# An eight-core LayerNorm, attention and gated-FFN kernel: another order of the first steps on four engines, one tensor for the gate and up weights, and a later load of the down weights

**Profiler page.** The page is one execution under the profiler, slowest core; times in us unless marked ns, Lnnn a source line. Parts: engine busy times, 40 slices in busy tenths (PEclk is TensorE's granted clock), DMA queues, the critical chain, the costliest instruction groups (busy, mean ns, idle before and its releaser), DMA issues.

```text
span 123.1 us, 2769 instructions; the slowest of 8 cores (120.7 to 123.1 us)
## 1 busy us (share of the span) xinstructions
PE 98.2 (80%) x964; PEld 80.6 (65%) x964; DVE 90.6 (74%) x221; ACT 81.7 (66%) x170; POOL 71.8 (58%) x80
## 2 busy tenths in 40 slices
PE   6940998497899999999967899979999989885100
PEld 6930985376579589579846899957886868643000
DVE  0028596799798965769659835669799998999892
ACT  4002332849747668448999599997989898777720
POOL 7005569869928707035080004987399999998580
PEclk9998559999999999999999999999999999999955
DMA  2899999999999999973000000000000000000005
GB/s 58 169 285 282 336 298 216 234 230 189 154 174 164 176 182 177 184 140 66 7 0 0 5 0 0 5 0 3 0 0 0 5 3 0 0 5 0 3 0 170
DMA packets 6302, 12.07 MB, mean 98 GB/s; under 512 B 272, under 2 KB 2960, under 8 KB 6160
## 3 DMA queue, kind: packets, MB, share of 16 engines
q0 software_dynamic: 2256, 5.51, 28.2%
q1 hardware_dynamic: 3088, 5.24, 14.6%
q10 hardware_dynamic: 944, 1.14, 3.7%
HBM read 16.87 MB, written 0.52 MB: 141 GB/s over the span
## 4 chain that ended last, share of the span: by engine, by line
PE 30%; POOL 25%; DVE 14%; issue 13%; ACT 10%; DMA 6%; POOLq 0%; DVEq 0%; ACTq 0%
POOL ysum L382 11%; PE bank L1119 7%; PE bank L1027 6%; DMA x_rows<-x 6%; PE bank L991 5%; PE bank L1216 5%; PE bank L1054 4%; DVE bn L688 3%; POOL h L388 3%; POOL x_rows L323 2%; DVE xnT L713 2%; POOL x_mul L360 2%; PE bank L1192 2%; DVE ysum L973 1%; DVE ysum_apart L764 1%
## 5 line engine op out<-in xcount | busy, mean ns | idle before, releaser
L382 POOL TENSOR_TENSOR ysum<-ysum,y_part 128x1024 f32<-128x1024 f32 (+1 forms) x13 | 26.7, 2057 | 13.2 <-ACT y_part L528 12.3
L764 DVE SCALAR_TENSOR_TENSOR g<-bank,gate_dq,g 128x256 f32<-128x256 f32 x37 | 17.7, 478 | 7.8 <-PE bank L1119 4.6
L1119 PE MATMUL bank<-xnT,gate 128*128 128x256 f16 x112 | 21.3, 272 | 2.0 <-DVE u L764 0.8
L1119 PE MATMUL bank<-xnT,up 128*128 128x256 f16 x112 | 21.4, 272 | 0.0
L528 ACT ACTIVATE y_part<-bank,down_dq 128x256 f32<-128x256 f32 x44 | 18.2, 492 | 2.2 <-PE bank L1119 2.2
L1119 PE MATMUL bank<-h,down 128*128 128x256 f16 x112 | 16.1, 272 | 2.3 <-DVE h L947 1.5
L764 DVE SCALAR_TENSOR_TENSOR u<-bank,up_dq,u 128x256 f32<-128x256 f32 x37 | 17.6, 475 | 0.0
L688 DVE BATCH_NORM_STATS2 bn<-x_rows 128x6 f32<-128x512 f32 x16 | 10.1, 681 | 8.4 <-DMA x_rows<-x 8.4
L1027 PE MATMUL bank<-xnT,wqkv 128*128 128x256 f16 (+1 forms) x72 | 12.7, 326 | 2.6 <-POOL wqkv L338 1.7
L991 PE MATMUL bank<-ident,x_rows 128*128 128x128 f32 x64 | 9.6, 295 | 6.1 <-POOL x_rows L323 6.0
L1119 PEld LDWEIGHTS bank<-h,down 128*128 128x128 f16 x112 | 10.3, 97 | 5.6 <-DVE u L764 1.6
(11 more groups left out here) (124 smaller groups left out, 196.2 us busy)
## 6 DMA issues: line engine op xcount, KB each, us to landing
x_rows<-x SPq DMA_DIRECT2D x3, 1024.0 KB, 19.3
down<-down_q POOLq DMA_DIRECT2D x1, 1792.0 KB, 40.1
gate<-gate_q POOLq DMA_DIRECT2D x1, 1280.0 KB, 23.1
up<-up_q POOLq DMA_DIRECT2D x1, 1280.0 KB, 30.5
x_rows<-x SPq DMA_DIRECT2D x2, 512.0 KB, 9.5
wqkv<-wqkv ACTq DMA_DIRECT2D x1, 768.0 KB, 10.0
x_res<-xT SPq DMA_DIRECT2D x1, 512.0 KB, 27.2
gate<-gate_q POOLq DMA_DIRECT2D x1, 512.0 KB, 13.3
```

Of the source, the lines that this page charges most:

```text
L382: nc.gpsimd.tensor_tensor(ysum[:, js[0]:], ysum[:, js[0]:], y_part[:, tile % Y_RING, js[0]:], ALU.add).then_inc(s["y_added"], 1)
L764: nc.vector.scalar_tensor_tensor(dst, ffn_out(item), scale, dst, ALU.mult, ALU.add).then_inc(s["dve_drained"], 1)
L1119: last = nc.tensor.matmul(ffn_out(item), w, moving, start=(part == 0), stop=(part == 1))
```

**Old kernel.**

- time, median of 3 runs: 124.46 us (124.36 to 124.66)
- the profiled execution's own time: 124.94 us
- its span, slowest core (core 7): 123.1 us
- spans of the eight cores: 120.7 to 123.1 us
- mean granted TensorE clock, lowest and highest core: 0.945, 0.981
- busy TensorE / VectorE / ScalarE / GpSimd, core 7: 98.2 / 90.6 / 81.7 / 71.8 us

**Reference program.**

```python
x = L0_attn_x                                   # (1, 2048, 512) f32
xn = layernorm(x)                               # (x - mean) / sqrt(var + 1e-5)
qkv = xn @ Wqkv + bqkv                          # Wqkv (512, 384): q, k, v of 128 each
o = softmax(q @ k.T / sqrt(128)) @ v
s = o @ Wo + bo                                 # Wo (128, 512)
# gate and up (1792, 512), down (512, 1792): int4 values times a scale per group of 128
h = silu(xn @ dequant(gate).T) * (xn @ dequant(up).T)
g = silu(h @ dequant(down).T)
out = x + s * g
```

**Patch.**

- The gate and up weights lie in one tensor, `gate_up_q`, and in one buffer, and each of their two stretches is loaded with one transfer in place of two.
- GpSimd normalises group 2 ahead of `split_k(0)` instead of behind it, and issues the load of the down weights behind that group instead of ahead of `scale_w(0)`.
- ScalarE drains the first tile of group 1 (`xn_hi`) ahead of `w_hi(0)`.
- VectorE takes the statistics of group 2 in one piece ahead of `xn_lo(1)`; before, one tile of it stood ahead of `xn_lo(0)` and three behind `xn_lo(1)`.
- TensorE does `turn_absmax` between the two transposes of group 0, and the ten filler products behind it are gone.

```diff
--- before.py
+++ after.py
@@ -138,14 +138,14 @@
 ACT_ITEMS = [i for i in FFN_ITEMS if not drained_by_vector(i)]
 
 
-def build(nc, x, xT, wqkv, wo, columns, gate_q, up_q, down_q, outT):
+def build(nc, x, xT, wqkv, wo, columns, gate_up_q, down_q, outT):
     with ExitStack() as ctx:
         def sb(name, shape, dt, scope=ctx):
             return scope.enter_context(nc.sbuf_tensor(name, shape, dt))
 
 
-        gate16 = sb("gate16", [P, HT, INNER], F16)
-        up16 = sb("up16", [P, HT, INNER], F16)
+        gate_up16 = sb("gate_up16", [P, 2 * HT, INNER], F16)
+        gate16, up16 = gate_up16[:, 0:HT], gate_up16[:, HT:2 * HT]
         down16 = sb("down16", [P, OT, HID], F16)
         cols = sb("cols", [P, COLUMNS], F32)
         gate_col = cols[:, GATE_AT:UP_AT].rearrange("p (o g) -> p o g", g=HT)
@@ -224,7 +224,7 @@
         turned_ps, spread_ps = bank[5][:, 0:P], bank[5][:, P:P + 4]
         ffn_ps, silu_ps = (bank[3], bank[4], bank[0], bank[1], bank[2]), bank[5]
 
-        names = """weights_landed wo_landed scales_landed residual_landed gate_landed up_landed gate_rest_landed up_rest_landed
+        names = """weights_landed wo_landed scales_landed residual_landed gate_up_landed gate_up_rest_landed
...
@@ -399,18 +399,16 @@
                                             ).then_inc(s["gu_added"], 1)
 
             normalise_group(0)
-            load_weights(gate16[:, :, first], gate_q[:, :, first], "gate_landed")
-            load_weights(up16[:, :, first], up_q[:, :, first], "up_landed")
+            load_weights(gate_up16[:, :, first], gate_up_q[:, :, first], "gate_up_landed")
             normalise_group(1)
-            load_weights(gate16[:, :, rest], gate_q[:, :, rest], "gate_rest_landed")
-            load_weights(up16[:, :, rest], up_q[:, :, rest], "up_rest_landed")
-            load_weights(down16[:], down_q, "down_landed")
+            load_weights(gate_up16[:, :, rest], gate_up_q[:, :, rest], "gate_up_rest_landed")
             scale_w(0)
             scale_w(2)
             w_lo(0, 2)
             w_lo(2, 3)
+            normalise_group(2)
+            load_weights(down16[:], down_q, "down_landed")
             split_k(0)
-            normalise_group(2)
             split_q()
             normalise_group(3)
             split_k(1)
@@ -562,8 +560,9 @@
             act.wait_ge(s["fit_ready"], 1)
             w_hi(1)
             normalise(ACT_NORMALISES[1])
+            xn_hi_group(1, 0, 1)
             w_hi(0)
-            xn_hi_group(1, 0, 2)
+            xn_hi_group(1, 1, 2)
             w_hi(2)
             act.wait_ge(s["qkv_scales_ready"], 1)
             store_k_hi(0)
@@ -816,7 +815,6 @@
             chain(nc.vector.scalar_tensor_tensor(bound[:, 1:2], absmax_all[:, 0:1], QKV_L1,
                                                  absmax_all[:, 1:2], ALU.mult, ALU.add))
             powers_of_two(slice(0, 3)).then_inc(s["fit_ready"], 1)
-            row_statistics(2, 0, 1)
             xn_lo(0)
             wk_lo()
             dve.wait_ge(s["fit_ready"], 1)
@@ -826,9 +824,8 @@
                                     ALU.mult, ALU.mult)
             nc.vector.tensor_scalar(bqkv_sc[:], bqkv_col, fit[:, 1:2], None, ALU.mult
                                     ).then_inc(s["qkv_scales_ready"], 1)
+            statistics(2)
             xn_lo(1)
-            row_statistics(2, 1, 4)
-            moments(2)
             statistics(3)
             xn_lo(2)
             split_v(1)
@@ -1086,8 +1083,7 @@
 
                     if pair == 0:
                         pe.wait_ge(s["xn_lo_ready"], GROUPS[3][0])
-                        pe.wait_ge(s["gate_landed"], 16)
-                        pe.wait_ge(s["up_landed"], 16)
+                        pe.wait_ge(s["gate_up_landed"], 16)
                     elif pair == 1:
                         pe.wait_ge(s["q32_ready"], 1)
                     elif pair == EARLY + 1:
@@ -1097,8 +1093,7 @@
                         wait_for_pair(pair - 2)
                     elif pair < AHEAD + F_RING:
                         if pair == AHEAD:
-                            pe.wait_ge(s["gate_rest_landed"], 16)
-                            pe.wait_ge(s["up_rest_landed"], 16)
+                            pe.wait_ge(s["gate_up_rest_landed"], 16)
                         pe.wait_ge(s["p_lo_ready"], KP - S_RING + 1 + pair - AHEAD)
                     else:
                         wait_for_pair(pair - F_RING)
@@ -1128,10 +1123,9 @@
             pe.wait_ge(s["ones_ready"], 2)
             keep_busy(WARM)
             pe.wait_ge(s["ident_ready"], 1)
-            for t in tiles_of(0):
-                transpose_xn(t)
+            transpose_xn(0)
             turn_absmax()
-            keep_busy(WARM // 8)
+            transpose_xn(1)
             spread_absmax()
             keep_busy(WARM // 4)
             for t in tiles_of(1):
@@ -1296,7 +1290,8 @@
         (L0_attn_bqkv, 1))], axis=1)
     shared = {
         "wqkv": np.asarray(L0_attn_Wqkv), "wo": np.asarray(L0_attn_Wo), "columns": per_output,
-        "gate_q": grouped(L0_ffn_gate_q), "up_q": grouped(L0_ffn_up_q), "down_q": grouped(L0_ffn_down_q),
+        "gate_up_q": np.concatenate([grouped(L0_ffn_gate_q), grouped(L0_ffn_up_q)], axis=1),
+        "down_q": grouped(L0_ffn_down_q),
     }
     shared = {name: np.ascontiguousarray(a) for name, a in shared.items()}
     maps = []
```

**After the run.** Faster: a run takes 1.6% less time than it did.

The changed kernel took 122.59 us (median; 122.43 to 123.15), beside 124.56 us for the kernel before on the same chip. The ratio is 0.9843, with a 95% interval of 0.9813 to 0.9873: about 1.96 us less. The profiled execution took 122.56 us, with spans of 119.0 to 120.4 us on its eight cores. The slowest was core 5 (core 7 before).

What follows compares the result with a forecast made beforehand. The prediction took a ring of short steps across engines to bound the start up to about 33 us, then TensorE. Its terms brought group 2's low parts 2.4 us earlier, 2.2 kept: 122.3 us, range 121.3 to 123.9 us.

Steps and rivals of the forecast that it cites:

- What was said to limit group 2: Transposes of group 2: TensorE's q, v and k products would limit them, some 2 to 2.5 us ahead of before.
- The gain before 33 us reaches the end: From 33 to 53 us TensorE is busy throughout, so what the start gains before 33 us should reach the end.
- The 0.2 us kept back for later waits: Softmax and FFN stages: they have waits of their own, so 2.2 us of the 2.4 us gain was kept.
- The largest values turned earlier: Start, VectorE's 1.20 us wait: with one transpose behind the turned maxima, all that hangs on the scale comes about 0.7 us earlier.
- 0.54 us for the down issue: GpSimd's list in the start: the issue of the down load, 0.54 us, leaves the path.
- 0.5 us for the merged one: GpSimd's list in the start: one gate and up issue in place of two, estimated at 0.5 us.
- the 22.8 us given for it: GpSimd's second weight split: it would end near 22.8 us instead of 24.53 us.
- terms that add up: Start, up to about 33 us: the engines' separate terms bring group 2's low parts 2.4 us earlier; 2.2 us kept.
- the 27.3 us given for the low parts: VectorE, group 2: it would reach the low parts near 27.3 us in place of 29.74 us.
- The clock as the strongest way to the other side: TensorE after 18 us: without ten fillers the clock may rise later, costing 3 us and giving about 125.2 us.
- x landing in time: Group 3 of x: it might not have landed when its statistics are due, near 24 us; a smaller miss.

**Why the prediction was right.**

The prediction was 122.3 us with a range of 121.3 to 123.9 us, from 124.46 us; measured were 122.59 us beside 124.56 us. The direction, the size and the place of the gain are right. What was said to limit group 2 was right for its transposes only, and one thing was not seen: the parts do not add.

**The main cause.** Between ScalarE's first weight split and the k product of group 2 (the first product 512 columns wide) the changed kernel takes 13.87 us on each of its cores, the kernel before 15.32 us (means of eight cores): 1.45 us less. Everything behind the k product takes 90.37 us after and 90.36 us before. VectorE's statistics of group 2 are moved into a stretch, 20 to 24 us, in which VectorE was busy for 2.12 of 4.00 us before, with a pause of 1.88 us, and 3.93 of 4.00 us after. With VectorE's order alone changed, that interval was 14.35 us and the kernel took 123.97 us (ratio 0.9949): that is 0.97 of the 1.45 us. With everything changed but VectorE's order it took 126.52 us (1.0158), against a ratio of 0.9843 with it. So VectorE's order is the part that decides. It is a gain by itself, and without it the rest of the change is a loss. Two things make that loss. The larger is one small instruction of VectorE, the scaling of the bias (`bqkv_sc`, three columns), that took 2.58 us beside GpSimd's weight splits and not 0.34 us: with a single statistic moved behind it, and all else in that kernel left, the time was 124.23 us (0.9944). The remaining 1.0% (0.9944 against 0.9843, some 1.2 us) is the place of the other three statistics: with them late, GpSimd waits 1.34 us for them, and the stretch behind the k product is 91.59 us and not 90.37 us.

**The gain before 33 us reaches the end.** The prediction took TensorE for the limit from 33 us on, and so let nearly all of an earlier start count. Right, and more exactly than it was put. The 0.2 us kept back for later waits was not needed: on the profiled slowest cores the k product of group 2 starts at 30.08 us instead of 32.72 us, and the span is 120.4 instead of 123.1 us. The median moved by less, 1.96 us, probably because that profile of before caught cores on which the path before the first weight split was long (6.62 us on the slowest, 5.78 us in the mean); the changed kernel's mean there is 5.45 us. How much of that difference is the change and how much the execution is not shown: with VectorE's order alone, which leaves TensorE's as it was, the mean was 5.45 us too.

**The largest values turned earlier: 0.7 us.** The prediction let all that hangs on the scale come 0.7 us earlier. The mechanism is right. The 1.20 us wait of VectorE's `row_max` is gone on the slowest core. With this order alone the kernel took 123.95 us, ratio 0.9952 (0.9935 to 0.9969), or 0.6 us, and the stretch behind the first weight split stayed at 15.34 us. On the profiled slowest cores the first weight split itself starts 1.19 us earlier (16.20 instead of 17.39 us).

**GpSimd: 0.54 us for the down issue and 0.5 us for the merged one.** Right in size where it was measured: the merged issue takes 0.97 us where gate and up took 0.83 + 0.74, so 0.60 us is saved. The second weight split of GpSimd ends at 22.03 us instead of 24.53 us, earlier than the 22.8 us given for it, most of the difference being the 1.19 us just named in place of 0.7 us. With GpSimd's part put back as before and the rest of the change left in, the kernel took 123.85 us, ratio 0.9919, about 0.9 us more than with it. Which share belongs to the merged load, to the down load and to the place of group 2 was not tried apart, and neither was ScalarE's one line.

**The step that failed: terms that add up.** The prediction added the parts up as if each were worth its term without the others. GpSimd's part alone was slower by 1.5 us (125.98 us, ratio 1.012), where the prediction counted an issue off the path. Normalising group 2 ahead of `split_k(0)`, the low part of k, pays only if the statistics are there; with VectorE's old order GpSimd waited 2.54 us for them, with `split_k(0)`, the down issue and `split_q` behind it. Then the factor of group 3 is late, ScalarE's normalising waits for that, ScalarE's store of v stands behind it, and VectorE's split of v behind that. The price is seen where the clock stays up: behind the k product of group 2 that kernel took 91.6 us and not 90.4 us.

**What limits group 2.** The prediction let TensorE's q, v and k products limit the transposes of group 2. The products do stand right ahead of them, without a pause, but the transposes start at 24.94 us instead of 28.35 us, 3.4 us earlier where 2 to 2.5 us were predicted, and they do not limit what follows: ScalarE has two of their high parts done at 26.68 us, and VectorE, with no idle time, comes to the low parts at 27.21 us, 2.5 us earlier than before. The chain of waits from 16.16 to 27.90 us after is VectorE alone. So the 27.3 us given for the low parts was met, but it was VectorE's list that set it.

**The clock as the strongest way to the other side.** The prediction feared that TensorE's clock would rise later without the ten filler products, at a cost of 3 us. That cost did not come, though the clock does stay low on some cores: without the ten fillers the eight transposes of group 1 took 1.97 us on four cores of the changed kernel and 1.18 to 1.36 us on the others. The stretch from the first weight split to the k product of group 2 is 13.86 to 13.89 us on all eight, so there was slack enough for it. In kernels where TensorE waited longer from 20 to 30 us the clock fell later, on some of their cores: with GpSimd's part alone, four cores show a granted clock of 0.66 to 0.69 from 28 to 33 us, and on them the stretch is 16.4 to 16.8 us and not 15.2 us. But behind it they took 1.2 us less than the others, so from the first weight split to the end the lower clock cost them 0 to 0.6 us.

**x landing in time.** The prediction named a late load of group 3 as a smaller danger. No statistics of group 2 or 3 waited for their loads after; they follow directly on VectorE's step before them at 18.88 and 23.23 us.

**What to carry to other kernels.**

Read which engine's list is in the chain and fill its idle time with work whose data are there already; here VectorE's pause of 1.9 us was visible in the kernel before. When two engines' lists are reordered together, think each one through without the other: a step moved ahead in one list is a loss until the other list delivers its input earlier, so the parts must be tried, and kept, as a set. Last, look at where small instructions fall in time against GpSimd's long ones, because one statistic moved a few places down VectorE's list was worth 2% of the kernel (a ratio of 0.9944 in place of 1.0158).

**What the runs showed of the hardware.**

A VectorE instruction on three columns could take as long as GpSimd needed. `bqkv_sc`, a `tensor_scalar` from SBUF to SBUF on 128 x 3 elements, took 2.58 us where it started 0.28 us ahead of GpSimd's two subtractions of 128 x 512 elements, and ended 0.04 us behind them. With one statistic of VectorE moved behind it, it came 0.9 us earlier and took 0.34 us, and with that one line the kernel went from 126.52 us (ratio 1.0158) to 124.23 us (0.9944). `var_eps`, a `tensor_scalar` on four columns, took 0.17 us in the kernel before and 0.97 us where it lasted to the end of the second subtraction. Not every such instruction lasts: in the same kernel as the 2.58 us, the changed one with VectorE's order put back, `unfit`, a `tensor_scalar` on the same 128 x 3 elements, took 0.15 us at 19.57 us, inside GpSimd's second scaling (19.07 to 20.19 us). Larger instructions pay as well: VectorE's low part of the k weights (`wk_lo`, 128 x 512, two inputs in SBUF) took 0.74 us before, 1.12 us in the changed kernel and 1.44 us with VectorE's order put back, where GpSimd's first scaling falls into it; of GpSimd's two scalings there the first took 0.69 us and the second 1.12 us. `bn_stats`, with one input, ran through the same GpSimd instructions at 2.46 us for four tiles, as elsewhere, and so did `xn_lo`, with one input in SBUF and one in PSUM (1.34 us for two, against 1.28).

The Trainium skill, page "SBUF — State Buffer", section "Who interferes with whom", says that GpSimd shares VectorE's second port pair, that a `tensor_scalar` in a 2-port mode needs that pair, and that whoever issues first has the pair for its whole instruction, while the other blocks fully. By that page `bn_stats`, with one input, should pass, and the trace agrees (2.46 us). By that page a `bqkv_sc` in such a mode, issued at 19.89 us, should be held to the end of the instruction that GpSimd was in, at 20.19 us; the trace shows it held longer, over the next two as well, to 22.47 us. No run shows in which mode `bqkv_sc` or `unfit` ran.

What the runs leave open is why `unfit` passed, and when the small instruction gets in between two of GpSimd's. It did, or was not held at all, at the end of GpSimd's first scaling (19.34 against 19.31 us) and, with GpSimd's part alone changed, between the two subtractions, which stood 0.07 us apart there (1.46 us instead of 2.58 us). It did not where three GpSimd instructions followed each other without any gap from 19.07 us on. So its price in one kernel can change with a few tenths of a microsecond: with GpSimd's part put back, `var_eps` took 0.47 us on two cores and 0.97 us on the other six.
